# Routing steps of VectorE with at most one SBUF input, and whole dbu blocks on VectorE, in a fused Mamba and routed FFN kernel

## What was changed

`max` and `max_index` read the affinities in PSUM, and the copy to SBUF is gone. The index is no longer cast to fp32: it is compared, as the integer that `max_index` wrote, with a table of expert numbers that one more TensorE product puts into PSUM beside the affinities. The sum of the ranks is written as an integer, without the cast behind it. Adding 1 for `alpha` moves from VectorE to ScalarE. And of five blocks (the second of a half: in chunks 0 and 1 one, in chunk 2 two, in chunk 3 one) VectorE makes all four quarters of `dbu`, where GpSimd made the last.

```diff
+        iota_b = sb("iota_b", [1, TT, E], BF16)
...
         def n_on_dve(b):
-            return NE4 if b == 0 or b >= NB - 1 else 3
+            g, h, q = place(b)
+            eased = q == 1 and (h == 1 and g < NCH - 1 or h == 0 and g > 1)
+            return NE4 if b == 0 or b >= NB - 1 or eased else 3
...
             def aff_fill(g):
                 pe.wait_ge(s_x1T_ready, g + 1)
                 for j in range(TT):
-                    last = mm(m_ps[:, 1, AFF + j * E:AFF + (j + 1) * E], x1T[:, j * P:(j + 1) * P], cent[:], start=True, stop=True)
+                    mm(m_ps[:, 1, AFF + j * E:AFF + (j + 1) * E], x1T[:, j * P:(j + 1) * P], cent[:], start=True, stop=True)
+                last = mm(m_ps[:, 1, AFF + TT * E:AFF + 2 * TT * E], ones_b[0:1, :], iota_b[:].rearrange("p t e -> p (t e)"),
+                          start=True, stop=True)
                 last.then_inc(s_aff_ps, 1)
...
             def alpha_exp(g):
                 act.wait_ge(s_top_ready, TT * (g + 1))
+                A(al_e[:], top[:, tiles(g), 0], ACT.Exp, scale=-0.5).then_inc(s_al_ready, 1)
+                act.wait_ge(s_al_ready, g + 1)
                 if g > 0:
-                    act.wait_ge(s_al1_ready, g)
-                A(al_e[:], top[:, tiles(g), 0], ACT.Exp, scale=-0.5).then_inc(s_al_ready, 1)
+                    act.wait_ge(s_alpha_ready, g)
+                A(al_1[:], al_e[:], ACT.Identity, bias=one_ap).then_inc(s_al1_ready, 1)
...
             def route_tokens(g):
                 dve.wait_ge(s_aff_ps, g + 1)
-                V.tensor_copy(aff[:], m_ps[:, 1, AFF:AFF + TT * E].rearrange("p (t e) -> p t e", t=TT)).then_inc(s_aff_ready, 1)
-                dve.wait_ge(s_aff_ready, g + 1)
+                by_tile = lambda at: m_ps[:, 1, at:at + TT * E].rearrange("p (t e) -> p t e", t=TT)
+                aff, iota = by_tile(AFF), by_tile(AFF + TT * E)
                 for j in range(TT):
                     V.max(top[:, TT * g + j, :], aff[:, j, :]).then_inc(s_top_ready, 1)
                 for j in range(TT):
                     dve.wait_ge(s_top_ready, TT * g + j + 1)
                     V.max_index(topi[:, j, :], top[:, TT * g + j, :], aff[:, j, :]).then_inc(s_topi_ready, 1)
                 dve.wait_ge(s_topi_ready, TT * (g + 1))
-                V.tensor_copy(eid[:], topi[:, :, 0]).then_inc(s_eid_ready, 1)
-                dve.wait_ge(s_eid_ready, g + 1)
-                V.tensor_tensor(onehot[:, tiles(g), :], iota8[:].unsqueeze(1).to_broadcast([P, TT, E]),
-                                eid[:].unsqueeze(2).to_broadcast([P, TT, E]), ALU.is_equal).then_inc(s_onehot_ready, 1)
+                V.tensor_tensor(onehot[:, tiles(g), :], iota, topi[:, :, 0:1].to_broadcast([P, TT, E]),
+                                ALU.is_equal).then_inc(s_onehot_ready, 1)
             def rank_tokens(g):
                 dve.wait_ge(s_rank_ps, g + 1)
                 if g > 0:
-                    dve.wait_ge(s_posf_ready, g)
+                    dve.wait_ge(s_pos_ready, g)
                 V.tensor_tensor(rank[:], onehot[:, tiles(g), :], m_ps[:, 1, 0:TT * E].rearrange("p (t e) -> p t e", t=TT), ALU.mult).then_inc(s_rank_ready, 1)
                 dve.wait_ge(s_rank_ready, g + 1)
-                if g > 0:
-                    dve.wait_ge(s_pos_ready, g)
-                V.tensor_reduce(posf[:], rank[:], AX_X, ALU.add).then_inc(s_posf_ready, 1)
-                dve.wait_ge(s_posf_ready, g + 1)
-                V.tensor_copy(pos[:, tiles(g)], posf[:]).then_inc(s_pos_ready, 1)
+                with nc.allow_low_precision(reason="whole numbers below 2**24"):
+                    V.tensor_reduce(pos[:, tiles(g)], rank[:], AX_X, ALU.add).then_inc(s_pos_ready, 1)
...
             def make_alpha(g):
-                dve.wait_ge(s_al_ready, g + 1)
-                if g > 0:
-                    dve.wait_ge(s_alpha_ready, g)
-                V.tensor_scalar(al_1[:], al_e[:], 1.0, None, ALU.add).then_inc(s_al1_ready, 1)
                 dve.wait_ge(s_al1_ready, g + 1)
                 V.reciprocal(rows[:, tiles(g), D_MODEL + 1], al_1[:]).then_inc(s_alpha_ready, 1)
...
+            V.tensor_copy(iota_b[:], route_sb[0:1, 0:E].unsqueeze(1).to_broadcast([1, TT, E]))
```

More of the change, by code:

```diff
@@ L181, in fused_mamba_routed_ffn @@
         x1T = sb("x1T", [P, T])
-        aff = sb("aff", [P, TT, E])
         top = sb("top", [P, NT, 8])
         topi = sb("topi", [P, TT, 8], U32)
-        eid = sb("eid", [P, TT])
         onehot = sb("onehot", [P, NT, E], BF16)
@@ L199, in fused_mamba_routed_ffn @@
         rank = sb("rank", [P, TT, E])
-        posf = sb("posf", [P, TT])
         pos = sb("pos", [P, NT], U32)
@@ L322, in fused_mamba_routed_ffn @@
         s_aff_ps = sem("aff_ps")
-        s_aff_ready = sem("aff_ready")
         s_top_ready = sem("top_ready")
         s_topi_ready = sem("topi_ready")
-        s_eid_ready = sem("eid_ready")
         s_onehot_ready = sem("onehot_ready")
@@ L332, in fused_mamba_routed_ffn @@
         s_rank_ready = sem("rank_ready")
-        s_posf_ready = sem("posf_ready")
         s_pos_ready = sem("pos_ready")
@@ L399, in fill_rows, with place @@
                 eng.dma_start(xs_dram[bass.ds(row, 2 * P), :].rearrange("(p a) d -> p a d", a=2), zrow[:]).then_inc(s_filled, 16)
+        def place(b):
+            return b // BLOCKS, b // NQ % H, b % NQ
         def n_on_dve(b):
-            return NE4 if b == 0 or b >= NB - 1 else 3
+            g, h, q = place(b)
+            eased = q == 1 and (h == 1 and g < NCH - 1 or h == 0 and g > 1)
+            return NE4 if b == 0 or b >= NB - 1 or eased else 3
         def n_dbu_pool(n):
@@ L423, in n_cs_pool @@
             return n - n_cs_dve(n)
-        def place(b):
-            return b // BLOCKS, b // NQ % H, b % NQ
         def dt_of(g, h):
```

## The program it belongs to

```python
# Mamba: for each of 256 channels and 16 states
dA  = exp(delta[l, d] * A[d, n])
dBu = (delta * u)[l, d] * Bm[l, n]
s   = dA * s + dBu                  # scan over l
y   = sum_n s[d, n] * Cm[l, n] + u * D
x   = layernorm(x + ((y * silu(res)) @ out_w + x))
# routed FFN
aff   = x @ centroids.T             # 8 affinities a token
eid   = argmax(aff)
alpha = sigmoid(sum(x * centroids[eid]))
xln   = layernorm(x) * ln_g[eid] + ln_b[eid]
out   = x + alpha * (relu(xln @ w1[eid] + b1[eid]) @ w2[eid] + b2[eid])
x     = layernorm(x + out)
```

## Where the time went without the edit

| | before |
|---|---|
| median of 3 runs | 367.51 us (367.25 to 368.3) |
| the profiled execution's own time | 366.7 us |
| its span in the trace | 364.9 us |
| VectorE busy | 294.9 us (81%) |
| GpSimd busy | 240.3 us (66%) |
| TensorE busy | 227.8 us (62%) |
| ScalarE busy | 215.4 us (59%) |
| scans of VectorE (L1141), 128 of them | 151.0 us |
| cs products of GpSimd (L1475), 63 of them | 147.5 us |
| last VectorE work of the scan stage ends | 275.3 us |

### Its profile

How to read it: one execution, slowest core, us unless ns; L and a number is a source line. 1 busy time by engine, 2 the same in 40 slices (tenths; PEclk the granted TensorE clock), 3 DMA queues, 4 the chain that set the end, 5 groups by cost and what they waited for, 6 DMA issues and landing times. The chain is left out here.

```text
span 364.9 us, 4470 instructions
## 1 busy us (share of the span) xinstructions
PE 227.8 (62%) x1030; PEld 115.3 (32%) x1030; DVE 294.9 (81%) x534; ACT 215.4 (59%) x490; POOL 240.3 (66%) x154
## 2 busy tenths in 40 slices
PE   3976485636957835796777326352416356999990
PEld 2412131102211412231143004120004345998980
DVE  1305699999999999999989999999993545687862
ACT  5677539887569875449976235632420425686871
POOL 0300659999999999599999779982890041243443
PEclk9995589555996565596665555655555559899996
DMA  6419880282391472291085166000003557689810
GB/s 164 117 46 226 199 227 7 41 223 84 120 200 35 116 202 83 78 209 34 10 183 163 58 142 177 0 0 1 7 22 117 210 148 234 193 247 297 265 55 8
DMA packets 26314, 45.13 MB, mean 124 GB/s; under 512 B 3607, under 2 KB 9989, under 8 KB 26288
## 3 DMA queue, kind: packets, MB, share of 16 engines
q1 hardware_dynamic: 24096, 41.89, 42.5%
q0 software_dynamic: 1472, 2.40, 2.2%
q10 hardware_dynamic: 720, 0.56, 0.6%
HBM read 24.61 MB, written 3.90 MB: 78 GB/s over the span
## 5 line engine op out<-in xcount | busy, mean ns | idle before, releaser
L1475 POOL TENSOR_TENSOR cs<-s_sb,c_rep 128x1024 f32<-128x1024 f32 x63 | 147.5, 2354 | 45.1 <-DVE s_sb L1141 44.8
L953 ACT ACTIVATE dA_ps<-delta_x,a_neg 128x512 f32<-128x512 f32 x128 | 86.1, 684 | 62.7 <-DVE s_sb L1141 57.4
L1141 DVE TENSOR_TENSOR_SCAN s_sb<-dA_ps,carry,dbu 128x512 f32<-128x512 f32 x64 | 77.2, 1262 | 0.1
L1141 DVE TENSOR_TENSOR_SCAN s_sb<-dA_ps,dbu 128x512 f32<-128x512 f32 x64 | 73.8, 1204 | 0.9 <-ACT dA_ps L953 0.3
L721 PE MATMUL y_ps<-cs,const_sb 128*32 128x512 f32 x256 | 52.8, 912 | 18.5 <-POOL cs L1475 9.8
L1117 DVE TENSOR_TENSOR dbu<-du_x,b_ps 128x1536 f32<-128x1536 f32 (+1 forms) x31 | 54.1, 1744 | 1.8 <-PE b_ps L703 1.8
L1514 POOL DMA_INDIRECT out<-late,cs x23 | 22.6, 983 | 40.4 <-DVE late L1363 40.1
L703 PE MATMUL b_ps<-bc_parts,selb 96*128 96x512 bf16 x32 | 16.0, 500 | 46.2 <-DVE dbu L1117 44.8
L1463 POOL TENSOR_TENSOR dbu<-du_x,b_rep 128x512 f32<-128x512 f32 x30 | 38.0, 1268 | 1.3 <-DMA b_rep<-bc_dram 0.7
L601 PE MATMUL m_ps<-hT,w_uk 128*128 128x512 f32 x64 | 34.3, 668 | 4.4 <-ACT res_raw L864 4.4
L1486 POOL DMA_INDIRECT xs_dram<-rows,pos x16 | 15.8, 987 | 24.9 <-DVE pos L1205 18.9
(11 more groups left out here) (176 smaller groups left out, 393.3 us busy)
## 6 DMA issues: line engine op xcount, KB each, us to landing
early<-in_w_pack SPq DMA_DIRECT2D x23, 515.0 KB, 4.6
delta_x<-early SPq DMA_DIRECT2D x32, 256.0 KB, 4.9
du_x<-early SPq DMA_DIRECT2D x32, 256.0 KB, 4.9
b_rep<-bc_dram SPq DMA_DIRECT2D x16, 256.0 KB, 3.1
c_rep<-bc_dram SPq DMA_DIRECT2D x16, 256.0 KB, 3.4
cs<-xs_dram SPq DMA_DIRECT2D x23, 65.0 KB, 3.4
x_sb<-in_x SPq DMA_DIRECT2D x4, 256.0 KB, 3.5
xs_dram<-zrow ACTq DMA_DIRECT2D x4, 130.0 KB, 3.8
```

Source lines behind the costliest of these rows:

```text
L953: A(dA_ps[:, G % DA_RING, :], delta_x[:, h, e, :], ACT.Exp, scale=a_neg[:, n:n + 1]).then_inc(s_dA_ready, 1)
L1141: V.tensor_tensor_scan(s_sb[:, G % S_RING, :], dA_ps[:, G % DA_RING, :], dbu[:, b % 2, e, :], init, ALU.mult, ALU.add).then_inc(s_scan_don ...
L1475: G_.tensor_tensor(cs[:, o:o + 2, :], s_sb[:, i:i + 2, :], c_rep[:, q, :].unsqueeze(1).to_broadcast([P, 2, T]), ALU.mult).then_inc(s_cs_po ...
```

## Forecast, written ahead of the run

VectorE was taken to bound the kernel up to 275 us: 367.5 - 13.7 + 2.7 = 356.5 us, and with some tenths lost 357.0 us, range 354.3 to 361.0.

## Timing with the edit

New time over old: 0.9725, so faster.

The changed kernel takes 357.12 us (median of 4 runs, 356.69 to 359.03) against 367.44 us before (4 runs): ratio 0.9725, 95% interval 0.9685 to 0.9765, so 10.3 us less. The profiled execution took 356.69 us, its span in the trace is 354.7 us.

The account below looks back on a forecast made before the run.

Parts of the forecast that it names:

- The step that carried it: Routing steps: long tiny VectorE instructions on SBUF alone wait for a resource shared with GpSimd; PSUM operands give comparisons 2.0 us back.
- What goes: VectorE routing: index casts 4.6 us, rank casts 4.6, affinity copies 0.7, alpha additions 1.8, shorter comparisons 2.0; together 13.7 us.
- What is added: VectorE, five blocks: a whole dbu lasts 2258 ns against 1727 for three quarters, 0.53 us each, 2.7 us more.
- The way to the end: Up to 275 us: VectorE time saved between scans moves later scans and the FFN, as long as GpSimd keeps up.
- The sum came out at 357.0 us: Whole kernel: 367.5 - 13.7 + 2.7 = 356.5 us, with some tenths for GpSimd, alpha over ScalarE and the reciprocal 357.0.
- The part behind the scans: Tail behind the last scan, on the path: about 0.7 of the 13.7 us saved lie there.
- The reciprocal that might be stretched: A reciprocal may now fall beside a GpSimd product and be stretched; counted within some tenths of a us.
- GpSimd would set the pace: GpSimd, 52.63 of 54 us busy from 152 to 206 us, would bind if only VectorE shrank; it needs five products removed.
- The way to the other side: GpSimd becomes the bound, scans wait for cs, larger dbu products still cost 2.7 us: about 369 us; chance of slower 0.03.

## Looking back

### Why the prediction was right

The step that carried it was this: tiny VectorE instructions with all operands in SBUF last up to 2.1 us because they wait for a GpSimd instruction, and with an operand in PSUM, or gone, that time comes off the end of the kernel. It was right, and this is the main cause of the measured 10.3 us. With the routing steps rewritten and the five `dbu` quarters left on GpSimd, the kernel took 359.44 us against 367.94, 8.5 us less, with no overlap between the times of the two. With the quarters moved and the routing steps left, it took 369.08, 1.1 us more. And 31 copies of 4 elements, put into the changed kernel, gave 375.15 us with their source in SBUF and 356.83 us with it in PSUM.

- **What goes, forecast 13.7 us.** It measured so: the casts (9.2 us together), the copy (0.7) and the addition for alpha (1.8) are gone, and the comparison fell from 2.8 to 0.8 us.
- **What is added, forecast 2.7 us for five whole dbu products.** They measured 2.7 us (2260 against 1727 ns, five times).
- **The way to the end: VectorE is the bound, so its time is the kernel's.** Right: from the first dbu product over three quarters of a block to the last cs product of VectorE (a product of states with C), the stage went from 226.5 to 216.6 us, 10.0 us less, and the part from there to the end from 93.5 to 92.0.
- **The sum came out at 357.0 us and 357.1 were measured, but so close a hit is luck: the sum left things out on both sides that cancel.** It left out that other instructions of the same kind stay and can be held up in turn: `nmr`, the shift of the layer norm with both inputs in SBUF, went from 1.4 to 3.4 us, and `full`, a table for the count of full tiles, from 0.28 to 0.92, together 2.6 us given back. The stage also began 1.2 us later (46.11 us against 44.90; in the traces of the six other kernels 45.28 to 46.69), for a reason that was not looked for. On the other side it left out that idle time would shrink. In the stage VectorE stood idle for 3.0 us before and for 1.0 us after, and 1.6 us of the difference is a wait of the gates (the products with `res`) for the state sums in `y_ps`, which is gone:

```profile
DVE late L1159 <- PE y_ps L721: 1.6, 2, 1.4
```

- **What these make together.** With no overlap counted twice, the stage lost 12.7 us of old steps, got 2.5 us of dbu and 2.6 us of `nmr` and `full`, and lost 2.0 us of idle time and 0.4 us of smaller things: 10.0. The part behind the scans lost 1.4 us where 0.7 was forecast. Of that, the way from the affinities of the last chunk to the first scatter shows 0.6 us (3.3 us before, 2.7 after). What the rest comes from, some 0.8 us, was not isolated; runs of the changed kernel differ by 2.3 us among themselves.
- **The reciprocal that might be stretched.** It was not: 156 to 172 ns, also in the middle of a GpSimd product. That step was wrong, and its price small.
- **GpSimd would set the pace if only VectorE grew shorter, so five quarters are moved.** This is not shown for the changed kernel. With the quarters left on GpSimd it is 2.3 us slower by the medians, but the times of the two overlap (357.5 to 359.76 and 356.69 to 359.03 us). Only 0.45 us in that trace are a scan that waits for GpSimd. Most of it is `nmr`, held up for 8.3 us in four instances where the changed kernel has 3.4. A fuller GpSimd need not be the reason: `nmr` took 1.4 us before, 0.6 with the quarters moved alone, and 0.7 in the changed kernel with the copies from PSUM, so its cost changes with where it falls against GpSimd's stream, and each kernel has one trace. With `nmr` made on ScalarE the direct wait is there: 355.69 us with the quarters on GpSimd, where one scan is idle for 2.37 us until GpSimd's quarter ends, against 355.55 with them on VectorE. The quarters then gain as much as they cost.
- **The way to the other side, about 369 us.** It didn't come about, since the changed kernel has no scan that waits for GpSimd. Its figure doesn't follow from its terms either: 367.5 and 2.7 make 370.2.

One instruction of the kind that the change is about stayed, and it is the longest. The last cs product, 128x1024, is made on VectorE with both inputs in SBUF, and GpSimd is then in a stretch of three such products. VectorE and GpSimd in the changed kernel, and then in the one with copies from SBUF, where this product met only the last 0.04 us of a GpSimd one:

```profile
262.68 3.85 DVE L1150 TENSOR_TENSOR cs<-s_sb,c_rep 128x1024 f32<-128x1024 f32 x1
258.48 6.96 POOL L1468 TENSOR_TENSOR cs<-s_sb,c_rep 128x1024 f32<-128x1024 f32 x3
```

```profile
281.46 1.23 DVE L1153 TENSOR_TENSOR cs<-s_sb,c_rep 128x1024 f32<-128x1024 f32 x1
279.16 2.34 POOL L1471 TENSOR_TENSOR cs<-s_sb,c_rep 128x1024 f32<-128x1024 f32 x1 [2.48 <-DVE s_sb L1145]
```

It takes 3.85 us before and after the change and 1.23 us where nothing holds it up, and it ends 1.1 us after GpSimd's last product (266.53 against 265.44 us). Let in at once, it would be done before GpSimd, so about 1.1 us more could be had there. This is an estimate from these rows; no kernel was run for it.

### What to carry to other kernels

Look in the trace for VectorE instructions whose instances differ tenfold in length, or which last three times as long as their size says, and lay them beside GpSimd's timeline: if the long ones end with a GpSimd instruction, the cure is to change the operand's place or the form (read PSUM, write the integer from the reduction, let ScalarE do it), not to make the work smaller. Look for all of them in such a stage, and count the remaining ones as part of the price: what they cost changes with where they fall. `nmr` cost between 0.6 and 8.3 us in the traces of kernels that differ elsewhere. For the same reason a difference of 1 to 2 us between two such kernels says little about the edit between them. Moving work off the second engine should be judged by the waits it removes: the five moved quarters cost 1.1 us alone, gained 2.3 us by overlapping times beside the rewritten steps, and 0.1 us once `nmr` was on ScalarE, and only one of them removed a wait that a trace shows.

### What the runs showed of the hardware

A VectorE instruction that waits for GpSimd is not always let in when the running GpSimd instruction ends. Most waits did end there (the cast of 1.58 us, the next GpSimd instruction following at once). But one `nmr` of 4 elements waited 5.21 us over two such boundaries, another 2.78 us over one, three copies (2.84, 3.18 and 5.22 us) over at least one, and the cs product of VectorE over one in seven of the eight kernels. Each of these got in only when GpSimd had run out of work. An exclusive lock that goes to whoever asks first would have let each in at the first boundary. The price of such an instruction is so not bounded by the longest GpSimd instruction (2.4 us here), but by how long GpSimd goes on without a gap. What decides between the two was not found out.

A 128x4 copy from PSUM cost no more than one from SBUF that nothing held up: 132 to 163 ns against 139 to 170 ns.

A reduction and a reciprocal from SBUF to SBUF (186 and 156 to 172 ns) were not held up by GpSimd, also where one of its products ran (at 201.97 and 202.07 us in the changed kernel), while casts and copies from SBUF to SBUF, also with one input, were. So "at most one SBUF input" is not enough by itself as a rule; the form counts too.
